# Causal attention of a two-layer decoder: sums of the softmax from the value product, normalised query by query

### What is the reference?

```python
qkv = jnp.einsum('btc,cd->btd', x, W_attn) + b_attn
q, k, v = jnp.split(qkv, 3, axis=2)
# 16 heads of 8 channels; q and k pass through _apply_rope
...
# scores q.k / sqrt(8), keys behind the query hidden, softmax over keys,
# times v, heads joined, then the product with W_proj and + b_proj
```

### What was edited?

A second pair of value tiles, `values_sums`, holds each head in 16 columns: 8 of values, then a column of ones, the rest zero; two heads share a 32-column block. In causal attention `weigh` runs one product per head, whose output rows are values and sum together, with two accumulation groups of columns instead of one. VectorE turns the result in 32x32 blocks so that queries stand on the partitions, takes 16 reciprocals per query, multiplies, and turns the heads back. The bank is released after the first turn. The other two attentions keep their path.

```diff
+            for v in sb["v_sums"]:
+                pool.memset(v[:, :, :, :], 0.0).then_inc(values_zero, 1)
...
+            pool.wait_ge(values_zero, 2)
+            for v in sb["v_sums"]:
+                for j in range(U):
+                    pool.memset(v[:, :, j:H:U, HALF * (j % 2) + DH], 1.0)
...
+HALF = 16
+ONE_PASS = ("causal",)
...
+    HEADS = OM[:, 0:2 * P]
...
+            def heads_free(n):
+
+                if n > 0:
+                    pe.wait_ge(heads_read if one_pass(n - 1) else heads_done, n)
...
-                if n - 2 > 0:
-                    pe.wait_ge(heads_done, n - 2)
+                heads_free(n - 2)
...
             def weigh(n):
                 pe.wait_ge(exp_done, 2 * n + 2)
-                if n > 0:
-                    pe.wait_ge(heads_done, n)
+                heads_free(n)
                 pe.wait_ge(neg_max_done, min(n + 3, NBT))
                 pe.wait_ge(pb_read, pb_uses["v", n // GB])
+                if one_pass(n):
+                    out = HEADS.rearrange("p (t a c) -> p t a c", a=2, c=32)
+                    for j in range(U):
+                        for u in range(U):
+                            mm = pe.matmul(out[rows_of(u), :, j // 2, :], V_SUMS[(n // GB) % 2][:, n % GB, U * u + j, :],
+                                           probs[n % 2][:, u, j, :].rearrange("p (t c) -> p t c", c=32),
+                                           start=j % 2 == 0, stop=j % 2 == 1)
+                    mm.then_inc(weighted, 1)
+                    return
...
             def normalise(n):
                 dve.wait_ge(weighted, n + 1)
+                if one_pass(n):
+                    if n > 0:
+                        dve.wait_ge(shares_done, n)
+                    dve.transpose(by_query[:, :, :].rearrange("p h c -> p (h c)"), HEADS).then_inc(heads_read, 1)
+                    dve.wait_ge(heads_read, n + 1)
+                    dve.reciprocal(per_query[:, :], by_query[:, :, DH]).then_inc(recip_done, 1)
+                    dve.wait_ge(recip_done, n + 1)
+                    if n > 0:
+                        dve.wait_ge(heads_done, n)
+                    dve.tensor_tensor(shares[:, :, :], by_query[:, :, 0:DH],
+                                      per_query[:, :].unsqueeze(2).broadcast_to([P, H, DH]), ALU.mult).then_inc(shares_done, 1)
+                    dve.wait_ge(shares_done, n + 1)
+                    if n - 1 > 0:
+                        dve.wait_ge(out_projected, n - 1)
+                    dve.transpose(o_t[n % 2][:, :], shares[:, :, :].rearrange("p h d -> p (h d)")).then_inc(heads_done, 1)
+                    return
...
-                    op = dve.tensor_tensor(V[G % 2][:, :, j:H:U, DH * j:DH * (j + 1)],
+                    tile, c = (V_SUMS, HALF * (j % 2)) if of_group(G) in ONE_PASS else (V, DH * j)
+                    op = dve.tensor_tensor(tile[G % 2][:, :, j:H:U, c:c + DH],
```

More of the change, by code:

```diff
@@ L119, in load_setup @@
         split, ones_zero, blank_made = sem("weights_hi_done"), sem("ones_zero"), sem("blank_made")
-        turned = sem("weights_turned")
+        turned, values_zero = sem("weights_turned"), sem("values_zero")
         @block.sync
@@ L254, in attention, with one_pass @@
     slots = sb["const"][:, U:2 * U]
-    V, maxes, head_ones = sb["v"], sb["maxes"], sb["head_ones"]
+    V, V_SUMS, maxes, head_ones = sb["v"], sb["v_sums"], sb["maxes"], sb["head_ones"]
+    def one_pass(n):
+        return kind(n) in ONE_PASS
     def x_of(n):
@@ L333, in attention @@
         o_t = [buf(f"o_t{j}", [P, P]) for j in range(2)]
+        by_query, shares = buf("by_query", [P, H, HALF]), buf("shares", [P, H, DH])
+        per_query = buf("per_query", [P, H])
         x_transposed, c_transposed, projected = sem("x_transposed"), sem("c_transposed"), sem("projected")
@@ L345, in attention @@
         recip_done, heads_done, x_kept = sem("recip_done"), sem("heads_done"), sem("x_kept")
+        heads_read, shares_done = sem("heads_read"), sem("shares_done")
         power_done, var_done, rstd_made, rstd_done = (sem("power_done"), sem("var_done"), sem("rstd_made"),
@@ L2432, in decoder @@
                 "v": [buf(f"values{i}", [P, GB, H, 32]) for i in range(2)],
+                "v_sums": [buf(f"values_sums{i}", [P, GB, H, 32]) for i in range(2)],
                 "head_ones": buf("head_ones", [P, U, 32]),
```

### Where does the old version spend its time?

The page is one execution under the profiler, slowest core; times in us unless marked ns, Lnnn a source line. Parts: engine busy times, 40 slices in busy tenths (PEclk is TensorE's granted clock), DMA queues, the critical chain, the costliest instruction groups (busy, mean ns, idle before and its releaser), DMA issues. The chain is left out here.

```text
span 1374.3 us, 34060 instructions
## 1 busy us (share of the span) xinstructions
PE 1162.7 (85%) x12667; PEld 884.9 (64%) x12667; DVE 878.9 (64%) x2024; ACT 675.9 (49%) x1304; POOL 786.4 (57%) x885
## 2 busy tenths in 40 slices
PE   1899999788888886899969999995699887499992
PEld 0577776555555555566646777774588886388882
DVE  3478887569999994766536666664589877322223
ACT  1244554334544532455435455444789754255551
POOL 3677786446555551444346665552878686765452
PEclk9999999779999998799969999998799998599996
DMA  9920000000000000000000000000000000476665
GB/s 345 381 87 2 2 3 2 15 15 16 15 16 21 10 9 2 0 1 1 1 0 2 3 2 3 2 3 11 21 7 13 9 25 32 128 216 205 196 189 187
DMA packets 51570, 75.45 MB, mean 55 GB/s; under 512 B 13118, under 2 KB 31683, under 8 KB 51152
## 3 DMA queue, kind: packets, MB, share of 16 engines
q1 hardware_dynamic: 43344, 60.57, 13.7%
q0 software_dynamic: 4544, 8.47, 1.8%
q10 hardware_dynamic: 3520, 4.23, 0.9%
HBM read 40.37 MB, written 31.70 MB: 52 GB/s over the span
## 5 line engine op out<-in xcount | busy, mean ns | idle before, releaser
L597 DVE TENSOR_REDUCE maxes<-bank 128x8 f32<-128x1024 f32 x192 | 234.5, 1222 | 56.1 <-PE bank L396 54.5
L524 ACT ACTIVATE self_probs<-bank 128x1024 f32<-128x1024 f32 x128 | 129.1, 1022 | 46.0 <-PE bank L428 45.5
L1475 POOL DMA_INDIRECT returned<-relu_y,relu_slots x78 | 76.3, 978 | 67.9 <-DVE relu_y L1451 51.5
L531 ACT ACTIVATE self_neg_max<-bank 128x512 fp32r<-128x512 f32 x64 | 38.2, 596 | 155.5 <-PE bank L442 155.5
L738 POOL TENSOR_TENSOR self_k_hi_m<-self_kq_hi,const 128x512 fp32r<-128x512 f32 x64 | 66.5, 1039 | 80.3 <-ACT self_kq_hi L552 80.3
L1412 ACT ACTIVATE relu_hidden<-bank,cols 128x256 f32<-128x256 f32 x156 | 73.8, 473 | 76.7 <-PE bank L1371 76.7
L1371 PE MATMUL bank<-latent_kq,relu_w_tile 128*128 128x256 f32 x312 | 94.8, 387 | 0.5 <-DVE latent_kq L1445 0.5
L1379 PE MATMUL bank<-relu_hidden,relu_w_tile 128*128 128x256 f32 x312 | 93.1, 381 | 0.0
L607 DVE RECIPROCAL self_recip<-bank 128x128 f32<-128x128 f32 x64 | 61.2, 957 | 31.6 <-PE bank L455 29.3
L603 DVE TENSOR_SCALAR bank<-bank 128x1024 f32<-128x1024 f32 x64 | 78.2, 1224 | 3.3 <-PE bank L416 3.3
L1445 DVE COPY latent_kq<-bank 128x256 f32<-128x256 f32 x39 | 16.6, 425 | 99.5 <-PE bank L1361 97.2
(11 more groups left out here) (393 smaller groups left out, 3486.6 us busy)
## 6 DMA issues: line engine op xcount, KB each, us to landing
relu_w_tile<-in_w_ffn SPq DMA_DIRECT2D x39, 512.0 KB, 3.5
routed<-blank SPq DMA_DIRECT2D x1, 19760.0 KB, 60.8
relu_slots<-routed SPq DMA_DIRECT2D x39, 130.0 KB, 3.1
x_all<-in_x SPq DMA_DIRECT2D x8, 256.0 KB, 8.3
x_before<-x_all SPq DMA_DIRECT2D x8, 256.0 KB, 2.3
relu_back<-returned SPq DMA_DIRECT2D x4, 512.0 KB, 7.9
latent_mask_rows<-returned ACTq DMA_DIRECT2D x4, 512.0 KB, 8.5
self_ctx_in<-in_ctx SPq DMA_DIRECT2D x8, 192.0 KB, 2.5
```

Source lines behind the costliest of these rows:

```text
L524: act.activation(probs[n % 2][:, 2 * pair:2 * pair + 2, :, :].rearrange("p u j q -> p (u j q)"), T[:, 2 * pair * GT:(2 * pair + 2) * GT], ...
L597: dve.tensor_reduce(out.rearrange("p j u -> p u j"), S.rearrange("p (u j k) -> p u j k", u=2, j=U), AX.X, ALU.max, negate=True).then_inc(m ...
L1475: pool.indirect_dma_start(returned[:, :], bass.IndirectOffsetOnAxis(ap=slots[t % NX][:, b, P:P + 1].bitcast(I32), axis=0), y[t % NY][:, b, ...
```

### How fast was the old version?

| | |
|---|---|
| Median of three runs | 1374.55 us (1373.58 to 1376.2) |
| Profiled execution | 1376.07 us, span 1374.3 us |
| Busy over the span | PE 1162.7, VectorE 878.9, ScalarE 675.9, GpSimd 786.4 us |
| Busy from 720 to 950 us (causal stage) | PE 225.77, VectorE 139.19, ScalarE 113.24, GpSimd 125.86 us |
| Granted TensorE clock, 720 to 950 us | 1.00 |

### Did it help?

The kernel now needs 1.6% less time.

The kernel after takes 1350.22 us (median of four runs, 1344.22 to 1353.89), the kernel before 1374.07 us beside it: a ratio of 0.9843, with a 95% interval of 0.9803 to 0.9884. That is about 24 us less by the medians, and 16 to 27 us by the interval.

A forecast was written before the change was run, and what follows sets the result against it. The prediction took TensorE to set the causal stage's pace, busy 225.8 of 230 us. 29 us saved minus 4 given back made 25, less 1 or 2 for jitter: 1351 us, between 1344 and 1361.

The forecast's parts named there:

- The sixteen matmuls, 0.9 us per batch, 29 us at most: TensorE, causal weighing: the product with ones vanishes in all 32 batches, about 0.9 us each, saving 29 us at most.
- The remaining sixteen cost what they cost: TensorE, causal weighing: the sixteen matmuls left per batch stream as many columns as before, so their cost should not change.
- VectorE's new steps cost together what goes away (0.4, 0.2, 0.3 and 0.3 us): Causal normalising: turn of 256 columns, reciprocal, multiply and turn of 128 match the old 958 ns reciprocal and 292 ns multiply.
- This stays off the path, since VectorE has over 2 us of slack per batch: Causal stage: the new normalising on VectorE should not delay TensorE, as VectorE has slack of over 2 us per batch.
- Given back: 0.2 to 0.3 us in half of the batches, 4 us, to the reduction of maxima: TensorE, 16 batches without projection behind weighing: waits 0.2 to 0.3 us because next scores overwrite the reduction's bank; 4 us.
- The extra fills of the setup cost nothing, since GpSimd is idle there: Setup: the additional memsets were claimed to lie where GpSimd is idle; no time was charged for them.
- The other side: turns of well over 1 us each: Causal normalising takes about 4 us, VectorE sets about 7.4 us per batch, near 1385 us; chance of slower 0.04.
- the prediction's further 1 or 2 us less, taken off for jitter: Whole forecast: 1 or 2 us deducted from the 25 us gain for new jitter.

### Why was the prediction right, and where a step was off?

The main cause: TensorE sets the pace of the causal stage, and the change takes sixteen matmuls per batch off it, the second product that made the sums of the softmax. With the new product run twice, so that TensorE had as many matmuls as before and everything else was the new kernel's, four batches took 29.16 us and the kernel 1374.71 us, as before the change (29.16 and 1374.07 us). With the sum product simply left out of the kernel before, and its old normalising kept, four batches took 26.07 us and the kernel 1353.06 us, as after the change (26.07 and 1350.22 us).

- **The sixteen matmuls, 0.9 us per batch, 29 us at most.** Right. From the weighing's start to the next product the time fell from 1.88 to 1.01 us, 0.87 us, in three of four batches, which over 32 batches is 28 us.
- **The remaining sixteen cost what they cost.** Right. They stream as many columns, now with values and sums in one result, and their mean stayed at 276 ns.
- **VectorE's new steps cost together what goes away (0.4, 0.2, 0.3 and 0.3 us).** Off in size: they take 0.45, 0.25, 0.45 and 0.31 us, 1.47 us in place of 1.25. The multiply made the most of it. The turn of 128 columns was close; the Trainium skill, "VectorE: DVE Perf Modes", section on the three transpose paths, has 311 ns for a 128x128 turn in bf16. By that figure, the trace agrees: the median of its 32 turns of that size is 311 ns, here in fp32.
- **This stays off the path, since VectorE has over 2 us of slack per batch.** Right in its outcome, too generous as a measure. Two more turns made normalising 0.99 us longer, and the batch with no projection and no input transposing lost 0.36 us: there 0.63 us were free, not 2. The other three of four batches lost nothing. Busy sums don't show how soon a result is wanted: normalising stands in front of the next reduction of maxima, and the scores that follow overwrite what this reduction reads, so TensorE waits for its end.
- **Given back: 0.2 to 0.3 us in half of the batches, 4 us, to the reduction of maxima.** The step that failed is where this lies. The wait exists and is 0.24 us long, but in one batch of four: with each reduction over half of the keys, the weighing in that batch was followed after 1.01 us instead of 1.25, and four batches took 25.82 instead of 26.07 us. The other batch counted has no projection behind its weighing either, but it has the transposing of inputs ahead of it, which gives the reduction time to end. In its place another wait came, which the prediction did not have: in the batch with the query projection 0.13 us is lost (it got 0.75 us shorter and not 0.88). By the timeline below it is a wait for ScalarE, which first rounds the keys there (0.63 us): its exponentials end at 819.09 us, just before the product that overwrites their input starts at 819.23; before, they ended at 837.41 and the product came at 838.07. No run took this wait away, but the shortened reductions left this batch at 6.39 us, so it is not the reduction. Together 0.24 + 0.13 = 0.37 us per four batches, 3 us over the stage instead of 4. That the size came out near is luck: the two errors nearly cancel.
- **The extra fills of the setup cost nothing, since GpSimd is idle there.** Right in its outcome: VectorE begins the first layer norm at 20.36 us before and at 20.16 us after, and in whole times the fills don't show: the new kernel with its product run twice has them and took 1374.71 us, the old one with only the sum product left out hasn't and took 1353.06 us. But GpSimd was not idle: in the first 20 us it was busy for 5.53 us before and 9.36 us after. In the five traces with the new fills the first reciprocal of the first attention comes at 65.5 to 67.5 us, in the two without them at 71.8 and 72.8 us; why is open, and the whole times don't show that it lasts.
- **The other side: turns of well over 1 us each.** They took 0.45 and 0.31 us. That a longer normalising can move the end is shown by the run with two more turns, in which four batches took 0.36 us longer.

The sum, 28 us less 3 us, is 25 us, and the stage gave 23.5 us. The difference lies in the last eight batches, which have neither projections nor inputs to transpose: from their first weighing to the last output product it was 41.4 us before and 36.5 us after, 4.9 us less, where twice the 3.09 us of four steady batches would be 6.2. In the first four of them TensorE waits the 0.24 us for the reduction in every batch. So the prediction's further 1 or 2 us less, taken off for jitter, fit the number by luck: no jitter shows in the stage, whose steady periods repeat to 0.05 us. The causal stage's gain and that of the medians, 24 us, agree; the 7.5 us that the profiled execution had gained before this stage are no part of it.

The lines behind the wait in the batch with the query projection, first after (exponentials, then the product that overwrites their input), then before:

```profile
817.17 1.92 ACT L553 ACTIVATE causal_probs<-bank 128x1024 f32<-128x1024 f32 x2
...
819.23 0.67 PE L403 MATMUL bank<-const_r 32*128 32x128 f32 x16
```

```profile
835.49 1.92 ACT L524 ACTIVATE causal_probs<-bank 128x1024 f32<-128x1024 f32 x2
...
838.07 0.77 PE L381 MATMUL bank<-const_r 32*128 32x128 f32 x14
```

### What carries over to other kernels?

Where one engine is busy throughout a stage, price a change by the time from the start of the step to that engine's next instruction, before and after, and then ask for each phase of the repeating pattern which result it now reaches too early. A second product that only makes row sums can ride in unused output rows of the first; the rearranging it asks of another engine is free only as long as that engine's next result isn't late, which an added load shows and busy sums don't. In a stage that repeats, compare periods within traces: here they repeat to 0.05 us where whole runs of one kernel spread over 10 us.

### What did the runs show of the hardware?

The multiply of the new normalising reads two tiles in SBUF, outside the accumulation banks, and took 291 ns where GpSimd was idle (the last three batches), but 420 to 610 ns whenever GpSimd was in the middle of one of its own products; in the run with two more turns in each normalising it took 770 ns at most places. The old multiply, with one operand in the accumulation bank, took 291 to 293 ns in all 32 batches. The timeline of VectorE and GpSimd of the kernel after:

```profile
804.84 1.04 POOL L784 TENSOR_TENSOR causal_q_hi_m<-causal_kq_hi,const 128x512 fp32r<-128x512 f32 x1
...
805.60 0.43 DVE L645 TENSOR_TENSOR causal_shares<-causal_by_query,causal_per_query 128x128 f32<-128x128 f32 x1
...
805.84 1.09 POOL L784 TENSOR_TENSOR causal_k_hi_m<-causal_kq_hi,const 128x512 fp32r<-128x512 f32 x1
```

The multiply ends at 806.03 us, 0.15 us after GpSimd's product ends at 805.88, and GpSimd's next product takes 1.09 us instead of 1.04. In the run with two more turns a multiply from 794.29 to 795.06 us again ended 0.16 us after the GpSimd product under way (793.86 to 794.90), and in all 29 batches of the kernel after in which GpSimd was at work the multiply ended 0.14 to 0.16 us after it. So it looks as if the multiply waited for GpSimd to finish; no run here tried it with GpSimd idle in the steady batches. The Trainium skill, "SBUF — State Buffer", section "SBUF: two separate sides", says that a VectorE instruction with two SBUF inputs and a GpSimd instruction that reads SBUF lock a pair of ports against each other for the whole instruction. By that rule, the trace agrees: its multiplies end a nearly fixed 0.15 us behind the other engine's instruction, instead of running along with it more slowly. In the other direction it shows only the 0.05 us by which GpSimd's next product is longer.

The clock at the start of the stage varies between executions. The granted clock was 0.50 (1.2 of 2.4 GHz) from 700 to 720 us in the kernel before, and 0.97 from 720 to 740; in the execution in which each causal reduction took only half of the keys it was still 0.50 from 720 to 740 us, with TensorE busy throughout. Whether the shorter reductions had a part in that stays open, as there was one run.
